# Second dense attention: GpSimd multiplies three of a pair's eleven gate tiles, VectorE the other eight

## What was changed

Tiles 2, 5 and 8 of each pair's second round (`BY_POOL`) are multiplied by GpSimd and no longer by VectorE, with the same operands and in place, as before. GpSimd counts them on a signal of its own, `PG`. ScalarE, before it writes a slot of the ring, waits for the signal of the engine that has the gate of tile t - 3; TensorE, before a `pv`, waits for the last gate that it needs on each of the two signals. The order of work is as it was.

```diff
+                PG = sig("pool_gated")
+                BY_POOL = (2, 5, 8)
...
+                def gated_to(e, p, last):
+
+                    e.wait_ge(DG, (p, max(t for t in range(last + 1) if t not in BY_POOL)))
+                    if last >= BY_POOL[0]:
+                        e.wait_ge(PG, (p, max(t for t in BY_POOL if t <= last)))
...
                             if first:
                                 e.wait_ge(PW, (p, kb, 1, 1))
                             else:
-                                e.wait_ge(DG, (p, (4 * kb + 3) // 3))
+                                gated_to(e, p, (4 * kb + 3) // 3)
...
                                 x = 11 * p + t
                                 dst = SGM[x % 3][:, 0:nu, :]
                                 if x > 2:
-                                    e.wait_ge(DG, ((x - 3) // 11, (x - 3) % 11))
+                                    e.wait_ge(PG if (x - 3) % 11 in BY_POOL else DG, ((x - 3) // 11, (x - 3) % 11))
...
-                        elif what == "tile" and i[1]:
+                        elif what == "tile" and i[1] and i[2] not in BY_POOL:
                             p, ps, t = i
                             u0, nu = TILES[t]
                             o = P[:, u0:u0 + nu, :]
...
                     def one(what, *i):
-                        if what == "bias":
+                        if what == "tile" and i[1] and i[2] in BY_POOL:
+                            p, ps, t = i
+                            o = P[:, 3 * t:3 * t + 3, :]
+                            e.wait_ge(AC, (what, *i))
+                            e.op.tensor_tensor(o, o, SGM[(11 * p + t) % 3][:, 0:3, :], ALU.mult).then_inc(
+                                *PG.up((p, t)))
+                        elif what == "bias":
                             loaded(e)
```

## What the kernel has to compute

```python
def _L1_attn_ref(sequence, ln_gamma, ln_beta, Wq, bq, Wk, bk, Wv, bv, Wo, bo, mu):
    ...
    q = _split_heads(x @ Wq.T + bq)
    k = _split_heads(x @ Wk.T + bk)
    v = _split_heads(x @ Wv.T + bv)
    scale = HEAD_DIM ** 0.5
    scores = jnp.einsum('bhqd,bhkd->bhqk', q, k) / scale
    scores = jax.nn.sigmoid(scores - mu) * jnp.exp(scores)
    scores = scores / jnp.sum(scores, axis=-1, keepdims=True)
    out = jnp.einsum('bhqk,bhkd->bhqd', scores, v)
    ...
    return out @ Wo.T + bo
```

## Where the time went without the edit

| | |
|---|---|
| Median of 3 runs | 3956.5 us (3955.06 to 3957.86) |
| Profiled execution: time | 3955.51 us |
| Profiled execution: span | 3953.4 us |
| Busy in the span: PE | 3285.9 us (83%) |
| DVE | 2653.6 us (67%) |
| ACT | 2497.0 us (63%) |
| POOL | 1411.1 us (36%) |
| Stretch of the gates (L831): first and last start | 1111.7 and 2149.9 us |

### One profiled run, no edit

The page is one execution under the profiler, slowest core; times in us unless marked ns, Lnnn a source line. Parts: engine busy times, 40 slices in busy tenths (PEclk is TensorE's granted clock), DMA queues, the critical chain, the costliest instruction groups (busy, mean ns, idle before and its releaser), DMA issues. The chain is left out here.

```text
span 3953.4 us, 53230 instructions
## 1 busy us (share of the span) xinstructions
PE 3285.9 (83%) x19900; PEld 1438.2 (36%) x19900; DVE 2653.6 (67%) x4256; ACT 2497.0 (63%) x4197; POOL 1411.1 (36%) x1418
## 2 busy tenths in 40 slices
PE   7999999999977777777777898889887999677776
PEld 4665222222211111111111566456654466323333
DVE  5236899999666656666566677467766423478887
ACT  2212777778889989899897676367643423325554
POOL 0530782010110120010000898189820443408886
PEclk9999999999978888888888999999998999888887
DMA  4121231110111000110000111011102021480001
GB/s 138 39 71 48 56 52 34 22 30 18 31 37 17 17 17 17 20 28 1 17 1 13 29 37 37 20 29 37 37 26 67 28 70 42 63 101 0 1 18 26
DMA packets 139703, 137.32 MB, mean 35 GB/s; under 512 B 41864, under 2 KB 104372, under 8 KB 139444
## 3 DMA queue, kind: packets, MB, share of 16 engines
q1 hardware_dynamic: 130420, 115.94, 13.5%
q0 software_dynamic: 8192, 16.79, 1.8%
q10 hardware_dynamic: 832, 1.18, 0.2%
HBM read 64.90 MB, written 33.82 MB: 25 GB/s over the span
## 5 line engine op out<-in xcount | busy, mean ns | idle before, releaser
L512 PE MATMUL PS<-t 50*128 50x512 bf16 (+2 forms) x3072 | 784.0, 429 | 288.1 <-ACT t L680 241.8
L680 ACT ACTIVATE t<-PS 128x1536 f32<-128x1536 f32 (+1 forms) x704 | 931.5, 1442 | 80.7 <-PE PS L512 74.5
L831 DVE TENSOR_TENSOR t<-t 128x1536 f32<-128x1536 f32 (+1 forms) x352 | 580.0, 1718 | 113.2 <-ACT t L680 113.1
L738 DVE TENSOR_REDUCE t<-PS 128x1 f32<-128x1024 f32 x512 | 603.0, 1219 | 46.2 <-PE PS L504 39.6
L660 ACT ACTIVATE t<-PS 128x512 f32<-128x512 f32 x1024 | 529.7, 607 | 128.8 <-PE PS L512 128.1
L597 PE MATMUL PS<-t 128*9 128x512 f32 x4096 | 574.9, 635 | 3.7 <-DVE t L831 1.5
L512 PEld LDWEIGHTS PS<-t 50*128 50x128 bf16 (+2 forms) x3072 | 156.2, 97 | 1063.2 <-ACT t L680 692.2
L1992 POOL TENSOR_TENSOR t<-t 128x512 f32<-128x512 f32 x128 | 159.9, 1270 | 561.9 <-ACT t L1854 560.5
L504 PE MATMUL PS<-t 48*128 48x512 bf16 x1024 | 339.7, 388 | 8.0 <-DVE t L738 5.4
L1312 POOL DMA_INDIRECT scr<-t x128 | 126.5, 988 | 300.4 <-DVE t L1303 137.1
L1881 ACT ACTIVATE t<-PS,t 128x128 f32<-128x128 f32 x512 | 179.9, 379 | 23.9 <-DVE t L1953 23.9
(11 more groups left out here) (382 smaller groups left out, 6155.4 us busy)
## 6 DMA issues: line engine op xcount, KB each, us to landing
t<-scr SPq DMA_DIRECT2D x384, 64.0 KB
t<-t SPq DMA_DIRECT2D x128, 128.0 KB, 2.3
scr<-t SPq DMA_DIRECT2D x96, 128.0 KB, 1.8
t<-t SPq DMA_DIRECT2D x16, 512.0 KB, 11.6
scr<-t SPq DMA_DIRECT2D x2, 2560.0 KB
t<-scr SPq DMA_DIRECT2D x16, 320.0 KB, 4.0
scr<-t SPq DMA_DIRECT2D x16, 320.0 KB, 2.7
t<-t SPq DMA_DIRECT2D x68, 32.0 KB, 2.0
```

What stands on the lines that cost most here:

```text
L512: return e.op.matmul(PS[:, bk, :], Kx[p // 4 % 2][lo:lo + rows, j, kb * 128:kb * 128 + 128], Qx[p // 4 % 2][lo:lo + rows, j, hf * 512:hf * ...
L680: e.op.activation(dst, PS[:, bk:bk + nu, :], ACT.Sigmoid if gated(p, ps) else ACT.Exp, scale=S8).then_inc(*(AC if ps else PW).up((what, *i)))
L738: e.op.tensor_reduce(MX[p % 2][:, side, qc:qc + 1], PS[:, b0:b0 + 2, :].rearrange("p a n -> p (a n)"), AX, ALU.max).then_inc(*DV.up(("max" ...
L831: e.op.tensor_tensor(o, o, SGM[(11 * p + t) % 3][:, 0:nu, :], ALU.mult).then_inc(*DG.up((p, t)))
```

## A guess before measuring

ScalarE was taken to bound the gated stretch: 2 x 1.4 - 1.2 = 1.6 us a pair over 32 pairs is 51 us, less 5, plus 3, giving +49 us, about 4005 us; 8 in 10 between 3964 and 4050 us.

## On the chip

New time over old: 1.0315, so slower.

The changed kernel takes 4081.8 us, median of 4 runs (4079.82 to 4090.12), against 3957.18 us for the kernel before in the same comparison: 124.6 us slower, a ratio of 1.0315 with a 95% interval of 1.0294 to 1.0336. The profiled execution has a span of 4080.1 us, before 3953.4 us. The gates' first and last start moved from 1111.7 and 2149.9 us to 1113.6 and 2268.6 us, so their stretch grew from 1038.2 to 1155.0 us: 116.8 of the 126.7 us between the spans. That is 3.65 us for each of the 32 pairs.

What follows compares the result with a forecast made beforehand.

Steps and rivals of the forecast that it cites:

- ScalarE sets the pace, VectorE is nearly as tight, and its relief brings little: Gated round: 1.36 us an activation on ScalarE, 1.61 us a gate on VectorE; taking gates off VectorE gives back 5 us.
- VectorE's remaining gates were taken to run as before: VectorE's gates beside GpSimd's: the forecast used 1.61 us each, with no term for GpSimd slowing them.
- ScalarE waits 1.4 us twice a pair for a slot: Ring of three, tiles 5 and 8: ScalarE waits 1.4 us each for a GpSimd gate of 4.0 us.
- The new wait hides the 1.2 us wait for TensorE: Ahead of about the seventh tile: the slot wait replaces ScalarE's 1.22 us wait for scores, leaving 1.6 us a pair.
- TensorE might be granted less: In the gated stretch: TensorE, idle more often, may get a lower granted clock; no size given.
- The ends of the sum: GpSimd gate length varied: 3.3 us gives 0.3 us a pair, +5 us in all; 4.3 us gives 2.2, +70 us.
- a rate of 2.8 ns an element: GpSimd's 4096-wide additions, 11.4 us here, 8.9 elsewhere: 2.8 and 2.2 ns an element, so a gate takes 3.3 to 4.3 us.

## Afterwards

### Why the prediction was right in direction and wrong in size

**The main cause.** A gate (the multiplication of a finished tile into the buffer `P`) of VectorE, with two inputs from SBUF, and one of GpSimd do not run at the same time: each holds the other out for a whole instruction. Giving three of eleven gates to GpSimd therefore didn't divide the work. It replaced 1.61 us on a shared resource by about 3.4 us on the same one. A round's gates need 8 x 1.61 + 3 x 3.45 = 23.2 us instead of 17.7; the trace shows 22.7. Of these 5 us a pair became 3.65 us longer, and 32 pairs are 116.8 of the 126.7 us between the two profiled spans. ScalarE's waits for gates grew from 3.5 to 115.3 us, while its waits for TensorE fell by 8.2 us. Three runs carry this: with all eleven gates left on VectorE and an unrelated multiplication on GpSimd beside them, for which nobody waits, a round took 27.65 us and the kernel 4237.09 us instead of 3962.71; with GpSimd only writing beside them, VectorE's gates kept 1762 ns and the time rose 0.40%; with VectorE's own gates cut to a few columns, GpSimd's took 3455 ns instead of 4634 and the time was that of the kernel before (ratio 1.0006, 0.9992 to 1.0020).

The Trainium skill, page "SBUF — State Buffer", section "Who interferes with whom", has this rule: a VectorE instruction with two inputs in SBUF contends with a GpSimd instruction that reads SBUF, and not with one that only writes. The page's section "Summary: rules for kernel authors" adds that the second one to issue is fully blocked until the first finishes. The traces agree for the gates: GpSimd's gate shows 4.97 us, where a VectorE gate of 1.61 and its own 3.45 are 5.06, and GpSimd's fills and VectorE's gates did not hold each other up.

**"ScalarE sets the pace, VectorE is nearly as tight, and its relief brings little" held.** With GpSimd's three gates cut to 8 columns of 512 the kernel gained 0.34%, 13 us; the prediction had 5 us. Its 1.61 us for a gate of VectorE is a mean over a row that ends with the short gate; a row of six whole ones took 10.10 us, 1.68 each, against ScalarE's 1.36.

**The step that failed: VectorE's remaining gates were taken to run as before.** The prediction let VectorE's company slow GpSimd a little (4.0 us a gate between 3.3 and 4.3), left VectorE's gates at 1.61 us and had no term for GpSimd holding them up. Measured: GpSimd 4.63 us in the mean, VectorE 2.85 us after 1.77. ScalarE's waits for VectorE grew from 3.5 to 21.2 us where the sum had taken 5 us off.

**"ScalarE waits 1.4 us twice a pair for a slot" came out nearly to the number, and partly by luck.** ScalarE waited 94.1 us for GpSimd, 2.9 us a pair against 2.8 forecast. In one round of the trace the two waits are 1.49 and 1.85 us: the first gate took 4.01 us, as forecast, the second 4.97, but ScalarE came later to its slot because it had waited for VectorE's gates in between. And the slot is only where the loss is seen. With a fourth slot no wait for GpSimd was left, and the kernel was as slow (ratio 1.0314): ScalarE then waited 60.4 us for VectorE's gates and 141.7 us for TensorE, which was busy and not idle ahead of such a wait (3.00 of 3.00 us at a granted clock of 0.50).

**"The new wait hides the 1.2 us wait for TensorE" failed too.** The sum took 1.2 us a pair, 39 us, off. ScalarE's waits for TensorE went only from 74.5 to 66.3 us: where one vanished ahead of the seventh tile, another of 1.33 us came at the start of the next round, at 1977.43 us. Two stretches ahead of it (start and end, length, busy time of PE, PEld, DVE, ACT and POOL with their instructions, granted clock, DMA share, GB/s):

```profile
1968.00:1972.00 4.00, 1.62 (x13) 0.27 (x13) 4.00 (x2) 2.06 (x2) 2.38 (x2) 0.94 0.00 0
1973.50:1976.40 2.90, 2.82 (x13) 0.29 (x15) 2.90 (x2) 2.39 (x3) 2.90 (x1) 0.50 0.51 106
```

While ScalarE waited for gates, TensorE was busy for 1.62 of 4.00 us. Then it was busy for 2.82 of 2.90 us at a granted clock of 0.50, the lower of its two levels (1.2 GHz): eight `pv` products took 1.89 us there and 1.04 us in the stretch before, and the scores came late. With VectorE's own gates cut to a few columns, where gates were hardly late, 25 us of these waits did vanish (74.5 to 49.6).

The prediction named, without a price, that TensorE might be granted less. It was: 0.76 of full speed in the gates' stretch after 0.84, with `pv` matrix products at a mean of 758 ns after 671. How much of the 124.6 us this took was not isolated. It is not the main cause: ScalarE's idle time grew by 181.6 - 78.0 = 103.6 us of the stretch's 116.8, and all of that is waits for gates; in the rest are activations that, standing alone, take 1.45 us instead of 1.36 in a row.

**The ends of the sum.** With the prediction's own numbers, 3.3 us a gate gives 32 x 0.3 - 5 + 3 = 8 us and not 5, and 4.3 us a gate 2.3 us a pair, 72 us and not 70. Neither slip decides anything.

**The signs were in the trace of before.** GpSimd's split of queries (L933 a cast, L934 a subtraction), each once without gates beside it and once beside them, and the row's addition (L903):

```profile
1167.91 0.61 POOL L933 CAST t<-t 128x512 bf16<-128x512 f32 x1 [3.48 <-DVE t L758]
1168.61 1.16 POOL L934 TENSOR_TENSOR t<-t 128x512 f32<-128x512 f32 x1
...
1157.07 2.66 POOL L934 TENSOR_TENSOR t<-t 128x512 f32<-128x512 f32 x1
...
1425.11 8.21 POOL L933 CAST t<-t 128x512 bf16<-128x512 f32 x1 [11.96 <-DVE t L758]
...
1293.05 11.42 POOL L903 TENSOR_TENSOR t<-t 128x4096 f32<-128x4096 f32 x1 [113.90 <-DVE t L786]
```

The prediction read the 11.42 us of L903 as a rate of 2.8 ns an element. VectorE's timeline of the same moment shows two gates and then additions from PSUM:

```profile
1292.82 2.89 DVE L831 TENSOR_TENSOR t<-t 128x1536 f32<-128x1536 f32 x2
1295.63 0.88 DVE L814 TENSOR_TENSOR t<-PS,t 128x128 f32<-128x128 f32 x4
```

The gates end at 1295.71. The same shape takes 8.88 us elsewhere, and 1293.05 + (11.42 - 8.88) = 1295.59: it waited for the gates to end and then ran at its own rate. Durations that jump from 1.16 to 2.66, or from 0.61 to 8.21 us, are then waits inside an instruction, not a slower rate. Priced so, 23.2 against 17.7 us a round in 32 rounds gives, as an estimate, some 176 us less what slack absorbs, and a range around that would have held the 124.6 us.

What stays open: some 10 us of the longer span lie outside the gates' stretch (8 of them after the last gate's start); the variants with other gates show 4 to 7 us there as well, and no run shows the cause.

### What to carry to other kernels

Before moving an elementwise instruction with two SBUF inputs from VectorE to GpSimd, ask whether VectorE has such instructions of its own at that moment; if so, the two queues are one, and the moved piece costs its GpSimd length, here 3.4 us instead of 1.6. Look at VectorE's instructions with one tensor from SBUF to SBUF as well (next section). Look for one instruction of fixed shape whose duration jumps in the trace: the difference is somebody else's instruction. And if a chain of waits ends at a buffer's slot, compare the total work behind the slots with the time of a round first: here a fourth slot took 55 us of waits for gates away, and the time stayed as it was.

### What the runs showed of the hardware that was not expected

VectorE's instructions with a single tensor input, from SBUF to SBUF, are held up as well, and even by fills. The same four `TENSOR_SCALAR` instructions of the layer norm in the kernel before, in the changed kernel, and in the run with fills beside unchanged gates:

```profile
1227.00 1.11 DVE L786 TENSOR_SCALAR t<-t 128x128 f32<-128x128 f32 x4
```

```profile
1240.47 4.26 DVE L794 TENSOR_SCALAR t<-t 128x128 f32<-128x128 f32 x4
```

```profile
1227.81 1.98 DVE L787 TENSOR_SCALAR t<-t 128x128 f32<-128x128 f32 x4
```

In the changed kernel they stand behind a GpSimd gate of 5.00 us that started at 1238.88 us, in the other run beside three fills that ran for 4.25 us from 1224.89 us. So a fill leaves VectorE's gates alone and not these. VectorE's `TENSOR_SCALAR` that reads PSUM kept its mean, 749 ns before and 748 in both runs. There are few of the held ones (36 in the stretch), so they cost some 22 us of VectorE's time in the changed kernel.

GpSimd may stand for a long time behind gates in a row. In the run with fills, a cast that takes 0.61 us by itself took 7.75 us, beside five gates that ran for 7.89 us without a gap:

```profile
1700.57 7.75 POOL L941 CAST t<-t 128x512 bf16<-128x512 f32 x1
```

```profile
1699.97 7.89 DVE L832 TENSOR_TENSOR t<-t 128x1536 f32<-128x1536 f32 x5
```

In the changed kernel a GpSimd gate waited for about one VectorE gate (4.97 us), and never stood behind a whole row of them (5.72 us was the longest; 7.48 us where three unrelated multiplications ran beside all eleven gates of VectorE). What decides between the two was not tested.
